# The constant of the normalisations as a column: a small tensor_reduce in place of a tensor_scalar with an immediate

### What does this kernel compute?

```python
def _layernorm(x, axis=-1, eps=1e-05):
    m = jnp.mean(x, axis=axis, keepdims=True)
    v = jnp.var(x, axis=axis, keepdims=True)
    return (x - m) / jnp.sqrt(v + eps)

x = _layernorm(x + attention_with_inner_norm(x, adj))   # A: masked attention, 8 heads; o + LN(o) inside
x = _layernorm(x + attention(x, adj))                   # B: masked attention with biases
x = _layernorm(x + norm_adj @ (x @ weight) + bias)      # C: graph convolution
x = _layernorm(x + max_relu_pool(x, adj, b))            # D: max over features of relu(...)
```

### What does the change do?

The tile mean_var gets a third column per graph, which GpSimd fills with the constant once, at the start, for all five normalisations. bn_aggr writes columns 0 and 1. The tensor_scalar that added the constant as an immediate becomes a tensor_reduce with add over columns 1 and 2. VectorE waits for the columns once, before its first reduce. For a pair of graphs the reduce reads two numbers per partition for each of the two it writes.

```diff
-        mean_var = {s: sb(f"mean_var_{s}", [P, NB, 2]) for s in norm_of}
+        mean_var = {s: sb(f"mean_var_{s}", [P, NB, 3]) for s in norm_of}
...
-                    last = nc.vector.bn_aggr(mean_var[s][:, b, :], stats[s][:, b, :])
+                    last = nc.vector.bn_aggr(mean_var[s][:, b, 0:2], stats[s][:, b, :])
                 last.then_inc(mean_ready[s], 1)
                 dve.wait_ge(mean_ready[s], p + 1 + part)
                 of = span(u, part)
-                ts(var_eps[s][:, of], mean_var[s][:, of, 1], EPS, None, ALU.add).then_inc(var_ready[s], 1)
+                if s == "I" and p == 0:
+                    dve.wait_ge(eps_ready, 1)
+                nc.vector.tensor_reduce(var_eps[s][:, of], mean_var[s][:, of, 1:3], AX_X, ALU.add).then_inc(var_ready[s], 1)
...
+            for t in mean_var.values():
+                last = nc.gpsimd.memset(t[:, :, 2], EPS)
+            last.then_inc(eps_ready, 1)
```

More of the change, by code:

```diff
@@ L172, in gnn_kernel @@
         ident_ready = sem("ident_ready")
+        eps_ready = sem("eps_ready")
         masks_ready = sem("masks_ready")
```

### What did one profiled run look like?

The page is one execution under the profiler, slowest core; times in us unless marked ns, Lnnn a source line. Parts: engine busy times, 40 slices in busy tenths (PEclk is TensorE's granted clock), DMA queues, the critical chain, the costliest instruction groups (busy, mean ns, idle before and its releaser), DMA issues.

```text
span 240.4 us, 6514 instructions; the slowest of 8 cores (238.9 to 240.4 us)
## 1 busy us (share of the span) xinstructions
PE 213.4 (89%) x2306; PEld 183.3 (76%) x2321; DVE 198.0 (82%) x502; ACT 200.2 (83%) x742; POOL 159.3 (66%) x167
## 2 busy tenths in 40 slices
PE   7998989989999999999999999999999898975430
PEld 2896868877888799989898888989898777764310
DVE  1364789899759978789989998998899889988985
ACT  4589999968998899999999999999898999643420
POOL 3048773837575757875896589667985487773773
PEclk9999999999999999999999999999999999989655
DMA  6990601010101010101001000100010000010012
GB/s 144 320 259 13 153 26 46 0 48 0 46 0 48 1 48 3 44 3 46 0 4 45 3 0 3 44 4 0 4 46 0 0 4 0 4 44 0 25 66 87
DMA packets 5072, 9.80 MB, mean 41 GB/s; under 512 B 560, under 2 KB 944, under 8 KB 5040
## 3 DMA queue, kind: packets, MB, share of 16 engines
q1 hardware_dynamic: 5040, 9.38, 13.0%
HBM read 7.28 MB, written 2.10 MB: 39 GB/s over the span
## 4 chain that ended last, share of the span: by engine, by line
PE 31%; ACT 30%; DVE 24%; issue 7%; POOL 5%; DMA 1%; DVEq 0%; POOLq 0%
ACT probs L709 19%; PE ring L345 8%; PE ring L423 5%; PE scores L388 5%; PE ring L398 4%; ACT pT L723 4%; POOL probs L1325 3%; DVE neg_max L984 3%; PE ring L361 2%; PE ring L411 2%; PE scores L374 2%; ACT oT_hi L727 2%; DVE stats_C L1016 2%; DVE stats_D L1016 2%; DVE result L1033 2%
## 5 line engine op out<-in xcount | busy, mean ns | idle before, releaser
L1325 POOL TENSOR_TENSOR probs<-probs,inv_denom 128x512 f32<-128x512 f32 x64 | 65.7, 1045 | 49.2 <-DVE inv_denom L990 49.2
L709 ACT ACTIVATE probs<-scores,neg_max 128x128 f32<-128x128 f32 x256 | 92.5, 418 | 6.9 <-DVE neg_max L984 6.9
L709 ACT ACTIVATION_READ_ACCUMULATOR probs<-scores,neg_max 128x1 f32 x256 | 65.8, 257 | 0.0
L984 DVE TENSOR_REDUCE neg_max<-scores 128x4 f32<-128x512 f32 x64 | 40.5, 682 | 7.6 <-PE scores L388 7.6
L723 ACT COPY pT<-ring 128x512 f32<-128x512 f32 x64 | 39.3, 683 | 5.4 <-PE ring L398 5.3
L398 PE MATMUL ring<-ident,probs 128*128 128x128 f32 x256 | 35.9, 277 | 3.3 <-POOL probs L1325 1.9
L398 PEld LDWEIGHTS ring<-ident,probs 128*128 128x128 f32 x256 | 28.1, 140 | 10.0 <-issue 3.9
L411 PE MATMUL ring<-pT,v 128*32 128x128 f32 x512 | 18.5, 277 | 1.6 <-ACT pT L723 1.5
L388 PEld LDWEIGHTS scores<-kT,qT 32*128 32x128 f32 x512 | 15.8, 186 | 5.0 <-issue 4.0
L388 PE MATMUL scores<-kT,qT 32*128 32x128 f32 x512 | 18.9, 283 | 0.0
L1290 POOL TENSOR_TENSOR xT_lo<-x_turned,xT_hi 128x512 fp32r<-128x512 f32 x8 | 10.4, 1296 | 10.5 <-ACT xT_hi L672 10.5
(11 more groups left out here) (136 smaller groups left out, 617.6 us busy)
## 6 DMA issues: line engine op xcount, KB each, us to landing
x_turned<-in_x_turned SPq DMA_DIRECT2D x8, 256.0 KB, 3.4
x_in_A<-in_x SPq DMA_DIRECT2D x8, 256.0 KB, 2.8
out<-result SPq DMA_DIRECT2D x7, 256.0 KB, 2.0
stage_A<-in_w_A SPq DMA_DIRECT2D x4, 256.0 KB, 5.5
stage_B<-in_w_B SPq DMA_DIRECT2D x2, 512.0 KB, 9.2
later_rows<-in_later_rows SPq DMA_DIRECT2D x1, 388.0 KB, 10.7
first_rows<-in_first_rows SPq DMA_DIRECT2D x1, 256.0 KB, 7.0
stage_conv<-in_w_conv SPq DMA_DIRECT2D x1, 256.0 KB, 10.6
```

The source lines that it names most:

```text
L709: last = nc.scalar.activation(probs[s][:, b, h, :], scores[g][:, slot * P:(slot + 1) * P], ACT.Exp, bias=neg_max[s][:, g, slot:slot + 1], ...
L984: nc.vector.tensor_reduce(neg_max[u % 2][:, g, :], scores[g][:].rearrange("p (n k) -> p n k", k=P), AX_X, ALU.max, negate=True).then_inc(m ...
L1325: tt(probs_, probs_, by, ALU.mult).then_inc(probs_ready[b * FC + c], 1)
```

### What were the times without the change?

| | |
|---|---|
| device time, median of 3 runs | 242.84 us (242.53 to 258.45) |
| span of the profiled execution, slowest core | 240.4 us (cores 238.9 to 240.4) |
| busy: TensorE, VectorE, ScalarE, GpSimd | 213.4, 198.0, 200.2, 159.3 us |
| VectorE instructions | 502 |
| chain that ended last: TensorE, ScalarE, VectorE, GpSimd | 31%, 30%, 24%, 5% |

### What was expected?

TensorE was taken to bound the middle pairs, with no single owner of the chain that ended last. Terms 1.05 + 1.8 + 0 + 2.1 = 4.95 us off 242.84 gave 237.9, stated as 238.0 us; range 236.1 to 240.8.

### What happened to the run time?

Change in run time: -2.5%.

The changed kernel takes 236.13 us (median of 4 runs, 235.89 to 236.18), the kernel before 242.69 us (median of 4 runs on the same occasions, one of them added since the prediction). The ratio is 0.9746, with a 95% interval of 0.9727 to 0.9765: 2.5% faster. A second measurement on another chip gave 235.96 us against 242.14 and the same ratio, 0.9746 [0.9723, 0.9769]. Two executions were disturbed and enter no ratio, one of the kernel before (258.45 us) and one of the second measurement (239.66 us); without them the medians are 242.53 and 235.76 us, and the gain of the first measurement is 6.4 us instead of 6.6.

A forecast was written before the change was run, and what follows sets the result against it.

The forecast's parts named there:

- R3: Rival, whole kernel: GpSimd holds the reduce as it held the tensor_scalar; nothing won, 1.3 us lost, 244.1 us; chance 5%.
- R4: Rival: VectorE, released earlier, has normalisations just miss GpSimd's start; up to 1.0 us per place, six places, 243.9 us; 2%.
- likeliest case: Whole kernel: the prediction's own sum, 4.95 us gained, holds; 237 to 239.2 us, chance 62%.
- R2: Rival: more comes than counted, first by freeing the second normalisation at 210 (some 1.0 us); 236.5 us, chance 12%.
- (a): Normalisation A at 48.09 us: its stall goes and ScalarE gets the row maximum earlier; 1.05 us.
- (b): Normalisation C at 140.64 us and two like it, a pair earlier and later: stalls go, 0.6 us each, 1.8 us.
- (c): Normalisation B in the pairs, at 144.61 us: its 0.25 us surplus only moves to x_in_D; gain 0.
- (d): The drain, from 180 us: stalls of A, B, D and C go; 0.4, 0.65, 0.4 and 0.65, together 2.1 us.
- R1: Rival: the wait only moves to the next instruction, losing half the drain and a third of the pairs' gain; 239.5 us, 19%.
- The second rule that was weighed: Skill's rule exempting one-SBUF-input instructions: x_in_D in the pairs would run freely, up to 0.75 us more; trace preferred, 0 taken.

The follow-up runs named there:

- experiment 1: Changed kernel with the immediate tensor_scalar back, one number per partition, once per graph instead of the reduce per pair: 235.73 us, ratio 0.9756.
- experiment 2: Changed kernel with a two-number tensor_scalar instead of the reduce, its constant read from the column as a scalar per partition: 243.6 us, ratio 1.0046.
- experiment 3: Changed kernel with a tensor_tensor adding the variance and constant columns instead of the reduce: 243.22 us, ratio 1.0027.
- experiment 4: Changed kernel with the reduce for normalisation C alone; A, B, D and I keep the old tensor_scalar: 238.47 us, ratio 0.9864.
- experiment 5: Changed kernel with the reduce in the drain alone and the old tensor_scalar before it: 239.33 us, ratio 0.9895.
- experiment 7: Kernel before, with the result's normalisation (held at 210) moved to where VectorE waits for TensorE, ahead of C's sum for unit 14: 241.3 us, ratio 0.9949.
- experiment 6: Kernel before, with the result's normalisation (held at 210) moved behind B's sum and statistics for the last unit: 242.99 us, ratio 1.0031.

### Why was the prediction right where it was, and where it was not?

The mechanism was right. The two-number tensor_scalar was held by GpSimd's running instruction, the reduce is not, and the time comes at the places that were named. Experiments 1 to 3 separate the hold from the column, the memsets and the kind of instruction. R3, the reduce held too, is out by 157 ns in every group, and R4 as well. 236.13 us lies 0.03 us inside the lower edge of the range, which is luck (the second measurement, 235.96, lies outside), and outside the likeliest case's own stretch (237 to 239.2): the gain was 6.4 to 6.6 us where 4.95 were forecast, and what happened is R2, in the form that it gave first.

- **(a) and (b)** were sized well: 1.11 for 1.05, and 1.65 for 1.8. In (b) two misses nearly cancel: the stretch brought 2.01, and the pause that moved, which no term had, took 0.35 of VectorE's lead back; experiment 1, without it, is some 0.3 us ahead of the kernel after from there on. In the one pair whose windows are shown TensorE was left with 0.04 us of waiting and could give no more. Two more normalisations of results, at 126 and 151 on core 3, fell from 0.82 to 0.50 us; the sum had them nowhere either.
- **(c)** is 0, but for half of its reason. B's hold did go and the wait did move to x_in_D, though with 0.02 to 0.12 us (0.75 to 0.85 for two, in the earlier trace rows 0.73) and not the 0.27 forecast. The row maxima behind wait for TensorE or GpSimd's rstd_B in any case.
- **(d), the drain, is the step that failed.** Of the places that it counted, the first group brought 1.15 instead of 1.45 and C and D 0.95 instead of 0.65: 2.10 together, as forecast. What the sum left out is the hold of the result at 210, 1.03 us, which it had only in the rival R2 with 12%. Its price was in the earlier trace rows. So was the sign that it was a close race: the two starts stood 0.35 us apart with the second instruction 0.33 behind the first, and B's and C's holds ahead of it, surpluses of 0.25 to 0.3, stood on VectorE's side of that race. A shift of 0.1 us was enough. Experiments 4 and 5 show that it goes with either half of the change. Experiment 7 shows that it is on the path: taken away by itself it gave 1.0 to 1.2 us, of which 0.41 to 0.48 on the cores at the full clock.
- **Unforeseen at 52 to 80:** -0.17, the swap of holds between x_in_C and conv_lo.
- **Unforeseen in the slowest cores:** the span gained 0.5 us more than core 3, by the clock of cores 6 and 7 (1.1 to 1.2 us each in the same stretch), argued from rows. Why the clock fell on these two and why it did not in the kernel after stays open. The prediction priced the drain on core 6 without looking at whether its neighbours had the same clock there; their windows would have shown it.
- **The reduce** cost 157 ns; 170 was taken, between 100 and 235. Some 20 of them on the path are 0.26 us, inside the terms above. The memsets are hidden as said: xT_lo on GpSimd starts at 4.79 after and at 4.77 in the earlier trace rows.
- **R1** was put at 19% for the whole kernel. It decides locally: conv_lo at 73, and x_in_D in experiment 6. In the drain no other instruction of VectorE is longer after than before by more than 0.06 us on core 3, so it took nothing of (d).
- **The second rule that was weighed** was read wrongly in the prediction. It exempts instructions with at most one SBUF input outside the two-port modes, and L1033 is itself a tensor_scalar, which can enter them. The Trainium skill (VectorE: DVE Perf Modes, "Mode 2×_2P") asks for an even, or matching odd, outermost dimension of more than one. The earlier trace rows and experiment 2 (587 ns) show the form with scalars per partition held, experiments 1 and 2 (150 and 214 ns) the single number free, as the page would have it. That L1033 runs in such a mode is argued, not shown: no row tells the mode.

### What carries over to other kernels?

Compare the mean of one small VectorE instruction across the places where it stands. If the same shape costs 170 ns here and 576 there, look at the long ones in the timeline: here each stood beside a running GpSimd instruction, and another form of the same arithmetic (a reduce over a constant column, or one number at a time) took the hold away for nothing. Then look at every other instruction that is held or nearly held behind it, and write down by how much it wins or loses its race: a hold of 1 us that hangs on 0.1 us belongs in the sum with its chance, not beside it. Read the drain on all cores before putting a price on it, the granted clock first. And compare the two kernels core by core, by the lead at the same instruction: a gain of the slowest core mixes the hold, the clock and where the core started.

### What did the runs show of the hardware that was not expected?

- A race of this kind turns within 0.1 us. A pair of VectorE instructions whose second starts 0.02 us ahead of GpSimd's (0.35 between the first starts) loses on eight of eight cores, at 0.07 to 0.08 (0.40) on four of eight, at 0.12 (0.45) on none. Who loses is longer by what is left of the other's instruction: VectorE by 1.0 to 1.1 us beside GpSimd's 1.27, GpSimd by 0.15 to 0.2 us beside VectorE's 0.40.
- A scalar that is read from memory costs 60 ns over an immediate (230 and 170 ns for two numbers, 214 and 154 for one).
- A reduce of four numbers to two takes 157 ns, less than the tensor_scalar of two numbers (170) and more than that of one (150 to 154).
- tensor_tensor is held even for one number per partition (348 ns on average of B's two, against 160 for D's, which is not).
- VectorE pauses once in the program with no wait in the profile (0.28 to 0.38 us). The pause stands at another instruction when one wait is added to VectorE's list, and is absent with 37 instructions more. Ahead of the reciprocal it put experiment 5 back by 0.36 us from there on.
